# Moving the attention output projection into the loop over (window, head) pairs, with two score banks in place of four

**Profile.** The page is one execution under the profiler, slowest core; times in us unless marked ns, Lnnn a source line. Parts: engine busy times, 40 slices in busy tenths (PEclk is TensorE's granted clock), DMA queues, the critical chain, the costliest instruction groups (busy, mean ns, idle before and its releaser), DMA issues.

```text
span 6646.2 us, 77978 instructions; the slowest of 8 cores (6639.0 to 6646.2 us)
## 1 busy us (share of the span) xinstructions
PE 6045.2 (91%) x28296; PEld 2706.9 (41%) x28296; DVE 1951.8 (29%) x3344; ACT 1106.5 (17%) x2056; POOL 278.9 (4%) x530
## 2 busy tenths in 40 slices
PE   4557557999999999999999999999999999999999
PEld 2223223444444444444444444444444444444444
DVE  1442443222222222222222222222222222222222
ACT  3333432111111111111111111111111111111111
POOL 0000000000000000000000000000000000000000
PEclk9557557999999999999999999999999999999999
DMA  4002011222212221112222222222122222221222
GB/s 93 12 1 51 1 29 20 35 36 38 39 33 38 39 36 35 33 32 38 39 39 39 39 39 38 36 39 38 33 39 36 39 35 36 39 39 33 36 35 66
DMA packets 80467, 240.38 MB, mean 36 GB/s; under 512 B 9330, under 2 KB 9346, under 8 KB 79074
## 3 DMA queue, kind: packets, MB, share of 16 engines
q0 software_dynamic: 75312, 218.33, 19.3%
q1 hardware_dynamic: 4786, 17.07, 0.8%
HBM read 445.29 MB, written 8.39 MB: 68 GB/s over the span
## 4 chain that ended last, share of the span: by engine, by line
PE 86%; DVE 6%; ACT 3%; issue 3%; SPq 1%; DMA 1%; DVEq 0%; ACTq 0%; POOLq 0%
PE pE L810 14%; PE pF L810 14%; PE pA L755 13%; PE pB L755 13%; PE pD L755 13%; PE pC L755 13%; ACT P_sb L432 2%; DVE rr L428 1%; DVE aof L480 1%; DVE P_sb L440 1%; PE pE L311 1%; PE pF L311 1%; DVE rr L437 1%; PE pE L797 1%; PE pF L797 1%
## 5 line engine op out<-in xcount | busy, mean ns | idle before, releaser
L810 PE MATMUL pE<-w2rg,act_sb 128*128 128x512 bf16 x4096 | 998.3, 388 | 65.4 <-DVE act_sb L773 51.4
L755 PE MATMUL pA<-xn2f,w1rg 128*128 128x512 bf16 x4096 | 969.2, 379 | 34.3 <-DVE x_sb L822 31.1
L810 PE MATMUL pF<-w2rg,act_sb 128*128 128x512 bf16 x4096 | 973.5, 381 | 0.0
L755 PE MATMUL pB<-xn2f,w1rg 128*128 128x512 bf16 x4096 | 968.3, 379 | 0.0
L755 PE MATMUL pD<-xn2f,w1rg 128*128 128x512 bf16 x4096 | 967.6, 379 | 0.0
L755 PE MATMUL pC<-xn2f,w1rg 128*128 128x512 bf16 x4096 | 967.6, 379 | 0.0
L766 ACT ACTIVATE a1st<-pB,b1c 128x512 bf16<-128x512 f32 x512 | 352.9, 689 | 3394.1 <-PE pB L755 3394.1
L773 DVE SCALAR_TENSOR_TENSOR act_sb<-pA,b1c,a1st 128x512 bf16<-128x512 f32 x512 | 384.4, 751 | 1454.0 <-ACT a1st L766 1454.0
L773 DVE SCALAR_TENSOR_TENSOR act_sb<-pC,b1c,a1st 128x512 bf16<-128x512 f32 x512 | 384.4, 751 | 1380.2 <-ACT a1st L766 1380.2
L810 PEld LDWEIGHTS pE<-w2rg,act_sb 128*128 128x128 bf16 x4096 | 394.5, 99 | 571.0 <-issue 136.4
L755 PEld LDWEIGHTS pA<-xn2f,w1rg 128*128 128x128 bf16 x4096 | 398.7, 98 | 525.6 <-issue 50.6
(11 more groups left out here) (187 smaller groups left out, 2021.1 us busy)
## 6 DMA issues: line engine op xcount, KB each, us to landing
w1rg<-w1r POOLq DMA_DIRECT2D x256, 512.0 KB, 5.1
w2rg<-w POOLq DMA_DIRECT2D x256, 256.0 KB, 8.1
x_sb<-x SPq DMA_DIRECT2D x4, 2048.0 KB, 47.9
out<-x_sb SPq DMA_DIRECT2D x16, 512.0 KB
wsl<-wqt POOLq DMA_DIRECT2D x2, 2048.0 KB, 20.9
wsl<-wkt POOLq DMA_DIRECT2D x2, 2048.0 KB, 33.5
wsl<-wvt POOLq DMA_DIRECT2D x2, 2048.0 KB, 14.8
wsl<-wot POOLq DMA_DIRECT2D x2, 2048.0 KB, 14.8
```

What stands on the lines that cost most here:

```text
L755: return e.matmul(ps[:], w1rg[:, slot, dc, hx, :], xn2f[:, dc, th * 512:(th + 1) * 512], start=(dc == 0), stop=(dc == DC - 1))
L810: return e.matmul(ps[:], act_sb[:, fsl, tt * P:(tt + 1) * P], w2rg[:, slot, dh * 512:(dh + 1) * 512], start=first, stop=fin)
```

**Timings so far.**

- time, three runs: 6648.03, 7238.62, 7776.31 us (median 7238.62)
- profiled execution: time, span of its slowest core: 6648.12 us, 6646.2 us
- other cores of that execution: 6639.0 to 6643.9 us, granted clock 0.94
- 198 to 476 us (pair loop, first half): PE busy 141.8, DVE 136.2, ACT 112.6 us; granted clock 0.50
- 476 to 512 us (output projection, first half): PE busy 32.3, DVE 23.3, ACT 9.7 us; granted clock 0.88
- 614 to 893 us (pair loop, second half): PE busy 142.0, DVE 136.5, ACT 113.1 us; granted clock 0.50
- 893 to 928 us (output projection, second half): PE busy 30.5, DVE 21.8, ACT 9.7 us; granted clock 0.89
- one residual add (L516), one row sum (L526), on DVE: 0.69 us, 1.22 us

**Computes.**

```python
def attn(x, Wq, Wk, Wv, Wo):              # q, k, v: heads of 64; qw, kw, vw: by windows of 128
    ...
    s_g = jnp.einsum('bhnqd,bhgd->bhnqg', qw, kg) * scale      # 64 global keys
    s_l = jnp.einsum('bhnqd,bhnkd->bhnqk', qw, kw) * scale     # 128 keys of the window
    attn = jax.nn.softmax(jnp.concatenate([s_g, s_l], axis=-1), axis=-1)
    out = jnp.einsum('bhnqg,bhgd->bhnqd', attn[..., :g], vg) \
        + jnp.einsum('bhnqk,bhnkd->bhnqd', attn[..., g:], vw)
    ...
    return out @ Wo.T
...
x = x + attn(_layernorm(x), Wq, Wk, Wv, Wo)
x = x + ffn(_layernorm(x), gate_w, gate_b, w1, b1, w2, b2)     # top 2 of 8 experts
```

**Modification.** The output projection of window t8 becomes a function, `pemit_oproj`, and is emitted at the head of iteration 21 + 16·t8 of the pair loop, one iteration after the copy of that window's last pair. It keeps its two banks pE and pF, so the scores have pA and pB alone, and scores of pair j now wait for the exponential of pair j-2.

```diff
-    S_banks = [pA, pB, pE, pF]
+    S_banks = [pA, pB]
...
         def pemit_S(pi):
             w8, head = pi // H, pi % H
-            sb = S_banks[pi % 4]
+            sb = S_banks[pi % 2]
...
             waits = [(c_act, v_q_act), (c_act, v_k_act),
-                     (c_act, vEXP.get(pi - 4, v_seed_act))]
+                     (c_act, vEXP.get(pi - 2, v_seed_act))]
...
         def pemit_front(pi):
-            sb = S_banks[pi % 4]
+            sb = S_banks[pi % 2]
...
-        for j in range(NPAIR + 2 * LAG + 1):
+        def pemit_oproj(t8):
+            v_ao_w = vAO[t8 * H + H - 1]
+            for dh in range(2):
+                gidx = t8 * 2 + dh
+                ps = proj_ps[gidx % 2]
+                waits = [vwo, (c_dve, v_ao_w)]
+                pv = v_evac_prev.get(("oproj", gidx % 2))
+                if pv:
+                    waits.append((c_dve, pv))
+                pv2 = v_evac_prev.get(("proj", gidx % 2))
+                if pv2:
+                    waits.append((c_act, pv2))
+                for ic in range(DC):
+                    def f(e, ps=ps, ic=ic, t8=t8, dh=dh):
+                        return e.matmul(ps[:], aof[:, ic, t8 * P:(t8 + 1) * P],
+                                        wsl[:, 1, ic, dh * 512:(dh + 1) * 512],
+                                        start=(ic == 0), stop=(ic == DC - 1))
+                    op("tensor", f, waits=waits if ic == 0 else [],
+                       inc=(c_pe if ic == DC - 1 else None))
+                v_mm = c_pe.v
+
+                def fr(e, ps=ps, t8=t8, dh=dh, hbase=hbase):
+                    xs = x_sb[:, hbase + t8, dh * 512:(dh + 1) * 512]
+                    return e.tensor_tensor(xs, ps[:], xs, ALU.add)
+                op("vector", fr, waits=[(c_pe, v_mm)], inc=c_dve)
+                v_evac_prev[("oproj", gidx % 2)] = c_dve.v
+                if dh == 1:
+                    tt = hbase + t8
+                    v_add = c_dve.v
+                    op("scalar", lambda e, tt=tt: e.activation(
+                        lnsq[:], x_sb[:, tt, :], AF.Square,
+                        accum_out=g_s2[:, tt:tt + 1]),
+                       waits=[(c_dve, v_add)], inc=c_act)
+                    op("vector", lambda e, tt=tt: e.reduce_sum(
+                        g_s1[:, tt:tt + 1], x_sb[:, tt, :], axis=AX.X), inc=c_dve)
+
+        for j in range(NPAIR + 24):
+            t8o = (j - 21) // 16
+            if j >= 21 and (j - 21) % 16 == 0 and 0 <= t8o < 8:
+                pemit_oproj(t8o)
             if 0 <= j - 2 * LAG - 1 < NPAIR:
                 pemit_pv(j - 2 * LAG - 1)
...
         v_aof_done[0] = c_dve.v
 
-        v_ao = c_dve.v
-        for t8 in range(8):
-            for dh in range(2):
...
```

More of the change, by code:

```diff
@@ L500, in build_nc @@
                 ps = proj_ps[gidx % 2]
-                waits = [vwo, (c_dve, v_ao)]
+                waits = [vwo, (c_dve, v_ao_w)]
                 pv = v_evac_prev.get(("oproj", gidx % 2))
@@ L522, in build_nc @@
                     op("scalar", lambda e, tt=tt: e.activation(
-                        lnsq[:, 0:D], x_sb[:, tt, :], AF.Square,
+                        lnsq[:], x_sb[:, tt, :], AF.Square,
                         accum_out=g_s2[:, tt:tt + 1]),
@@ L527, in build_nc @@
                         g_s1[:, tt:tt + 1], x_sb[:, tt, :], axis=AX.X), inc=c_dve)
+        for j in range(NPAIR + 24):
+            t8o = (j - 21) // 16
+            if j >= 21 and (j - 21) % 16 == 0 and 0 <= t8o < 8:
+                pemit_oproj(t8o)
+            if 0 <= j - 2 * LAG - 1 < NPAIR:
+                pemit_pv(j - 2 * LAG - 1)
+            if 0 <= j - 2 * LAG < NPAIR:
+                pemit_tr(j - 2 * LAG)
+            if 0 <= j - LAG < NPAIR:
+                pemit_front(j - LAG)
+            if j < NPAIR:
+                pemit_S(j)
+        v_aof_done[0] = c_dve.v
         v_attn_tail_pe[0] = c_pe.v
```

**After the run.** New time over old: 1.0186, so slower.

The changed kernel takes 1.0186 times as long as before (95% interval 1.0135 to 1.0237); it is slower, and whether by 2% is unclear. Two runs behind this interval (6804 and 6814 us) have one half of the chip's cores at a slightly lower clock, as some executions of every kernel here do; the times without that, which the text uses from here on, are 6751.0 to 6755.4 us after and 6646.6 to 6650.1 us before, +1.6%. The two profiled executions have spans of 6749.3 and 6646.2 us, +103.1 us.

What follows compares the result with a forecast made beforehand. The prediction took the pair loop to be paced by a VectorE and ScalarE round trip of 2.17 us, not TensorE. It summed 6648 - 48 (ends of halves) + 77 (two banks) + 110 (tiles) = 6787 us, range 6735 to 6840.

Steps and rivals of the forecast that it cites:

- The two banks: Pair loop: scores wait for the exponential of pair j-2, joining TensorE to the trip; 0.3 us more times 256 pairs, +77 us.
- The steps that the prediction counted: One pair's trip between exponential ends: 0.24 us, about 0.2, at least 0.64, 0.38, 0.45 + 0.51; 2.4 to 2.5 us.
- The tile in the loop: Pair loop: bursts of 3.57 and 2.67 us, add and row sum delay the softmax; 7.9 us for each of 14 tiles, +110 us.
- The gain at the end: End of each half: of 30.4 us of projection matmuls only the last tile's 6.2 us stay; 2 x 24.2 = 48 us removed.
- The sum: Whole kernel: 6648 - 48 + 77 + 110 = 6787 us.
- The likelier class: Whole kernel: slower by over 2%, chance 0.55, against 0.42 for within 2% and 0.03 for faster by over 2%.
- share of 14%: The loop over 128 (window, head) pairs of each half, with the projection behind it, was put at 14% of the span.
- The strongest other way: Pair loop: TensorE work fits beside VectorE's normalisation, pair stays at 2.17 us; 6710 us, within 2% (that class: 0.42).

**Why the prediction was right in its mechanism and high in its sum.**

The kernel became slower by 103 us (6749.3 us of span against 6646.2) for two reasons that add, 56 and 103 us, less a gain of 50 us at the ends of the halves and 6 us elsewhere that were not followed up. With two score banks, the scores of a pair wait for the exponential of two pairs earlier, so TensorE's scores and P·V product became part of every pair's round trip: 2.40 us between exponentials in place of 2.18, 56 us over the 254 intervals. And the projection of a tile stands as one block of 16 matmuls, two adds and a row sum in lists that are worked through in order, so the softmax waits for the block: 9.75 us on average for an interval with a tile, 103 us over the 14 tiles. This is the larger of the two.

- **The two banks: the step that was off most.** The prediction said that they would put TensorE into the trip, at 2.4 to 2.5 us a pair and +77 us. The mechanism was right: with two banks alone, and the projection left behind the loop, the pair took 2.40 us and the cores' spans grew by 59 us. The size of this term was wrong: "0.3 us more than now, times 256" measured 0.22 us on 254 intervals, +56 us. The steps that the prediction counted add to 2.42 us, but it took 2.47, and it compared this with the regular 2.17 where the loop's mean before was 2.18. That the steps came out so near 2.40 is in part luck: from the exponential to the scores it is 0.14 us, not 0.24 (which was the delay from ScalarE's copy to P·V), the scores take 0.32 us, not 0.2, and from the P·V start to the copy it is 0.58 us, not 0.64.
- **The tile in the loop.** The prediction said 10.3 us from exponential to exponential, 7.9 more than a pair, for 14 tiles, +110 us. Measured are 9.75 us on average, 7.35 more, +103 us. What was off is the length of the burst: it was taken from the end of the half before, 3.57 and 2.67 us, but in eight of the 14 tiles the clock rose earlier, the second group took 1.74 to 2.03 us, and the interval was 9.0 to 9.7 us. The other six had 10.3 to 10.5 us, as forecast.
- **The gain at the end.** The prediction said that 48 us would go from the ends of the halves and one tile of 6.2 us would stay at each. From the last exponential to the last projection matmul it is 34.3 and 34.8 us before, 9.7 and 9.5 after: 50 us.
- **The sum.** 56 + 103 - 50 = 109 us, less 6 us outside these stretches: 103. The forecast was 139 us, 6787 us; the time was 6751, inside the range of 6735 to 6840. Of the 36 us too much, 21 lie in the term for the two banks, 7 in that for the tiles, 2 in the gain and 6 outside the terms. With 56 in place of 77 the forecast would have been 6766 us, 1.8% over 6648: this term put it above 2%. The likelier class, slower by over 2%, is not shown: 6751 us is 1.6% over 6648, and the interval of the ratio (1.0135 to 1.0237) lies on both sides of 2%. The prediction's share of 14% for the loops and the projection is everything up to 928 us; the two loops and the two projections behind them are 628 of 6646 us, 9.4%. No term used it.
- **The strongest other way** was that TensorE's work behind the short ring fits beside the normalisation, the pair stays at 2.17 us and the time is 6710 us. With two banks alone the pair took 2.40 us, which rules it out.
- **Whether the work or its place costs.** Its place, and two things about it. With four score slots packed into the two banks and the projection still one block, the kernel took 6702 to 6705 us: the pair was back at 2.25 us, but a tile still cost 6.3 us. With the same slots, two matmuls in each of eight iterations and later adds it took 6649 to 6651 us, as much as before the change: an iteration with two matmuls took 2.23 us, like one without, and 2.9 us of adds and sum a tile (41 us for 14 tiles) with an added wait (about 18 us) use up what the ends gained. The same spreading with two banks took 6797 us, 0.97 us more for each iteration with two matmuls. So without the scores' lead the matmuls in the loop are paid in full, in a block or spread; with it a block still costs, and only the spread projection was hidden.

**What to carry to other kernels.**

Before moving work into a software-pipelined loop, find which engine runs ahead and which buffers give it that lead; buffers taken from it for the new work can put a half idle engine onto the round trip, and then what is added to it is paid in full, as the matmuls were here. Work that fits by busy share must also fit by position: in in-order lists, place it in pieces no longer than the wait that it is to fill, and have its consumer come an iteration or two later (here both were done at once). When buffers are smaller than a bank, one bank can hold several slots; the wait that kept engines from using the bank at once cost 0.07 us a pair here.

**What the runs showed of the hardware that was not expected.**

- A wait that was already met was not free: with one more wait ahead of the row maximum, for scores done 1.6 us earlier, the step from the copy to the maximum took 0.17 us in place of 0.11, and the pair 2.23 us in place of 2.17. The kernel before has both steps too: 0.17 us ahead of the copy, which has such a wait for a P·V product long done, 0.11 us ahead of the maximum, which has none. No run adds the wait alone.
- In bursts of the same 16 matmuls, after the same loop, the granted clock rose at different points: the second group took 1.74 us in the first tile (granted clock 1.00) and 2.83 us in the second (0.64). The Trainium skill (TensorE: Matmul & The Clock Gate, section What's actually happening) says that how many matmuls run at the lower clock at a kernel's start differs from run to run; here it differs from tile to tile in one run.
- Spread over the loop, the projection ran at the lower level throughout (granted clock 0.50, TensorE busy for 170.1 of 262 us), while the changed kernel with its bursts had 0.57 on average and 132.7 us busy. The lower clock cost the spread version nothing on the trip: its iterations with two matmuls took 2.23 us, like those without.
